# A transformer tower on one core: the next unit's mixing ahead of the turn-over, its values ahead of the feed-forward

## The chip, the cores and the metric

The kernel runs on one core of a Trainium2 chip. The metric is the device time of one execution in microseconds. The engines of the core run queues of their own and meet at semaphores: TensorE (PE; its weight loads are PEld), VectorE (DVE), ScalarE (ACT), GpSimd (POOL) and SyncE (SP), which issues DMAs.

## The reference, cut to what matters

64 images are cut into 36 patches each and projected to 256 columns. An attention block with a delta-rule recurrence and a feed-forward follows, then two rounds of a mixture of experts. The change touches only the second half of the attention block:

```
n = layernorm(x, ln1);  v = silu(n @ Wv)            # "values", 8 heads of 128
o = gdn_recurrence(q, k, v, alpha, beta) @ Wo       # "mix", then "out_project"
x = x + o
h = layernorm(x, ln2)                               # "second_norm", "turn_over", "rows_over"
x = x + (gelu(h @ W1 + b1) @ W2 + b2)               # "feed_up", "feed", "feed_down"
```

## The kernel before

The 64 images make 8 units (0 to 7) of 8 images, 288 tokens. The recurrence is rewritten: for each image and head a 36x36 matrix is built and solved (on DVE, in batches of two units), and mixing multiplies the values with it. All products are made with pairs of f16 halves, three matmuls for one. In the profile this stage lies at 386 to 701 us, in `phase_attend`.

For each unit `u` PE goes through these steps; the numbers of matmuls are for one unit.

- `out_project(u)` (L492, 72): reads `ot_h`, `ot_l`, writes banks 6 and 7 of PSUM.
- `feed_down(u - 1)` (L529, 72): reads `at_h`, `at_l` (in the profile `g_gsb`), banks 4 and 5. For `u` of 0, `values(1)` stands here.
- `turn_over(u)` (L500, 6 transposes): waits for `n_tok` (in the profile `bproj`), banks 6 and 7.
- `mix(u + 1)` (L480, 72): 8 heads over banks 0 to 3, so heads 4 to 7 wait until ACT and DVE have taken heads 0 to 3.
- `feed_up(u)` (L517, 48): 8 products over banks 0 to 3; needs `ht_h` and `ht_l` (`qk_hi`, `qk_lo`). The last four wait for ACT's `a_act`.
- `values(u + 2)` (L463, 36): 6 products over banks 0 to 3.

The other engines follow with an order of their own, written out by hand, and nothing reorders it:

- ACT: `rows_over(u)` (L616, L620: takes the turned rows, names `wp_hi`, `qk_hi`), `heads(u + 1)` (L610, 8 copies), `feed(u)` (L629 Gelu and L632 copy, 8 each), `values(u + 2)` (L600 Silu and L604 copy, 6 each; the source buffer is `g_qks`, the result is `wall_hi`). Between Gelu and Silu the compiler puts a table load.
- DVE: `residual(u)` (L807, statistics to L801; `pos` is `x2`), `second_norm(u)` (L815), `rows_done(u - 1)` (L831, statistics to L801), `rows_over(u)` (L821), `heads(u + 1)` (L789, 8), `last_norm(u - 1)` (L838), `feed(u)` (L826, 8). Behind that, in four units, stands the work on the last batch of matrices, "the late list": `matrices` behind unit 0 (L755 to L758), 13 columns (L769, L773) behind units 1 and 2 each, and 9 columns with `finish` (L780 to L783) behind unit 3. Its result is needed from unit 6 on.
- POOL: the root for `second_norm(u)` (L678), `residual(u)` (L682, L684), the root for `last_norm(u - 1)` (L678), `values(u + 2)` (L692, 6, the low halves `v_lo`). In unit 0 an `inverse_root` (L674) stands ahead of `values(2)`.
- SP: loads the matrices of a unit into `wbd` once the unit ahead of it is mixed.

`values` has two buffers `vs` between ACT and POOL, so tile `t` on ACT waits for `v_lo` of tile `t - 2`.

Of the kernel before, what the change touches and what calls it, by code (L numbers as in the profile page):

```python
# [18 lines left out]
H, DK = 8, 128  # L19
# [3 lines left out]
UNITS = IMAGES // UNIT_IMAGES  # L23
# [21 lines left out]
ONE = 1  # L45
# [304 lines left out]
def phase_attend(nc, m):  # L350
# [9 lines left out]
    with ExitStack() as own:  # L360
# [36 lines left out]
        FC = F // 128  # L397
        VH = len(GROUPS) * 2
        BANKS = 4
# [5 lines left out]
        def _(pe):  # L405
# [43 lines left out]
            def values(u):  # L449
                for g, (i0, n) in enumerate(GROUPS):  # L450
                    rows = n * SEQ
                    for half in range(2):
                        t = 2 * g + half
                        if t >= BANKS:
                            pe.wait_ge(v_act, ONE + u * VH + t - BANKS + 1)
                        elif u >= 2:
                            pe.wait_ge(a_act, ONE + (u - 2) * FC + FC - BANKS + t + 1)
                        terms = [x for k in range(KD) for x in passes(
# [7 lines left out]
            def mix(u):  # L466
                pe.wait_ge(w_loaded, 128 * u + 128)
                pe.wait_ge(v_hi, ONE + u * VH + VH)
                pe.wait_ge(v_lo, ONE + u * VH + VH)
                for h in range(H):  # L470
                    if h >= BANKS:
                        pe.wait_ge(o_hi, ONE + u * H + h - BANKS + 1)
                        pe.wait_ge(o_lo, ONE + u * H + h - BANKS + 1)
# [30 lines left out]
            def feed_up(u):  # L504
                pe.wait_ge(nt_hi, ONE + u + 1)
                pe.wait_ge(nt_lo, ONE + u + 1)
                for f in range(FC):
                    if f < BANKS and u + 1 < UNITS:
                        pe.wait_ge(o_hi, ONE + (u + 1) * H + H - BANKS + f + 1)
                        pe.wait_ge(o_lo, ONE + (u + 1) * H + H - BANKS + f + 1)  # L510
                    else:
                        pe.wait_ge(a_act, ONE + u * FC + f - BANKS + 1)
# [37 lines left out]
            for u in range(UNITS):  # L550
# [3 lines left out]
                else:  # L554
                    feed_down(u - 1)
                turn_over(u)
                if u + 1 < UNITS:
                    mix(u + 1)
                feed_up(u)
                if u + 2 < UNITS:  # L560
                    values(u + 2)
            feed_down(UNITS - 1)

        @block.scalar
        def _(act):
# [88 lines left out]
            for u in range(UNITS):  # L654
                rows_over(u)
                if u + 1 < UNITS:
                    heads(u + 1)
                feed(u)
                if u + 2 < UNITS:
                    values(u + 2)  # L660

        @block.gpsimd
# [68 lines left out]
        def _(dve):  # L731
# [135 lines left out]
            for u in range(UNITS):  # L867
                residual(u)
                second_norm(u)
                if u >= 1:  # L870
                    rows_done(u - 1)
                rows_over(u)
                if u + 1 < UNITS:
                    heads(u + 1)
                if u >= 1:
# [691 lines left out]
```

## Time and profile before

| | us |
|---|---|
| median of 3 runs | 1378.1 (1377.13 to 1379.73) |
| the profiled execution's own time | 1380.0 |
| its span | 1378.2 |
| PE busy in the span | 1003.4 (73%) |
| DVE, ACT, POOL busy | 830.9, 560.0, 496.3 |
| mean granted clock of PE, in parts of full | 0.853 |

The span is cut below where `out_project` of each unit begins on PE: units 0 to 6 begin at 393.2, 437.9, 474.8, 513.9, 555.4, 595.8 and 632.6 us, and unit 7 at 661.7. In a timeline, a row gives the start, the duration of a run of like instructions, the engine, the line, the operation, the tiles, the shapes and the count, and in brackets how long the engine was idle before it and what ended that. A duration includes the pipeline, so the next instruction can start before it ends. A granted clock of 1.00 is 2.4 GHz, 0.50 is 1.2 GHz.

### The profile page before, as it was taken

Reading aid. Unit: us, or ns where it says so; the run is one execution under the profiler, and the core shown is the slowest. Engines: PE = TensorE matmul, PEld = TensorE weight load, DVE = VectorE, ACT = ScalarE, POOL = GpSimd, SP = SyncE. Lnnn points to the kernel's source line nnn. Section 1 sums busy time; section 2 is a strip of 40 time slices with the busy share of each in tenths; the row PEclk is TensorE's granted clock in tenths of the full one; section 3 lists DMA queues with packets and bytes.
Section 4 is the critical chain, followed back from the end, with each engine's and each line's share of the span. In section 5 each row is a group of like instructions: output and inputs, shape, how many; then the busy total and the mean of one; then the engine's idle time right before and its main releaser. Section 6 shows DMA issues by size and latency. Waiting matters only on the chain. (4 is left out here: it accounts for less than half of the span.)

```text
span 1378.2 us, 24822 instructions
## 1 busy us (share of the span) xinstructions
PE 1003.4 (73%) x8476; PEld 728.5 (53%) x8477; DVE 830.9 (60%) x1998; ACT 560.0 (41%) x1018; POOL 496.3 (36%) x362
## 2 busy tenths in 40 slices
PE   3676977777668998899945059999940629999980
PEld 3674644444357777778734036666620516666650
DVE  2884259696736876854548954444447874444435
ACT  2434855656535645455427713233211102332220
POOL 4441060606246324333116824344312213444430
PEclk9877989899878999999965569999975559999995
DMA  6230120312210000100017501111232201111117
GB/s 214 104 119 1 32 72 22 81 28 75 68 33 11 11 12 11 28 7 7 1 63 205 167 28 56 57 53 57 57 88 69 70 19 47 53 57 58 53 42 206
DMA packets 69809, 84.09 MB, mean 61 GB/s; under 512 B 47584, under 2 KB 52384, under 8 KB 69216
## 3 DMA queue, kind: packets, MB, share of 16 engines
q1 hardware_dynamic: 58016, 47.87, 12.5%
q0 software_dynamic: 8256, 22.56, 5.3%
q10 hardware_dynamic: 3456, 12.58, 3.1%
q8 instruction: 51, 0.84, 0.3%
q14 instruction: 30, 0.25, 0.1%
HBM read 56.45 MB, written 26.53 MB: 60 GB/s over the span
## 5 line engine op out<-in xcount | busy, mean ns | idle before, releaser
L1072 POOL DMA_INDIRECT y_d<-e_ys,e_target x86 | 84.9, 987 | 234.3 <-DVE e_ys L1397 234.3
L1257 ACT ACTIVATE e_gt_h<-ps 128x512 f16<-128x512 f32 x86 | 51.3, 597 | 226.8 <-PE ps L1160 226.8
L1150 PE MATMUL ps<-experts_hi,e_xt_h 128*128 x344 | 131.9, 383 | 0.7 <-ACT e_xt_h L1248 0.4
L1150 PE MATMUL ps<-experts_hi,e_xt_l 128*128 x344 | 131.9, 383 | 0.0
L1150 PE MATMUL ps<-experts_lo,e_xt_h 128*128 x344 | 131.9, 383 | 0.0
L1385 DVE SCALAR_TENSOR_TENSOR e_raw<-ps,e_raw 128x512 f32<-128x512 f32 x86 | 59.5, 692 | 108.8 <-PE ps L1150 108.8
L1063 POOL DMA_INDIRECT e_raw<-zn_d,e_token x86 | 84.2, 979 | 83.5 <-DVE e_target L1364 58.0
L692 POOL TENSOR_TENSOR wall_lo<-g_qks,wall_hi 108x512 f16<-108x512 f32 (+1 forms) x48 | 68.5, 1438 | 121.8 <-ACT wall_hi L604 121.4
L1389 DVE TENSOR_TENSOR e_gt_l<-ps,e_gt_h 128x512 f16<-128x512 f32 x86 | 59.5, 692 | 66.5 <-ACT e_gt_h L1257 66.5
L1170 PE MATMUL ps<-experts_hi,e_gt_h 128*128 x344 | 93.8, 273 | 3.1 <-DVE e_gt_l L1389 3.1
L1170 PE MATMUL ps<-experts_hi,e_gt_l 128*128 x344 | 93.8, 273 | 0.0
L1170 PE MATMUL ps<-experts_lo,e_gt_h 128*128 x344 | 93.8, 273 | 0.0
L741 DVE TENSOR_TENSOR qk_lo<-g_qks,qk_hi 128x576 f16<-128x576 f32 x64 | 51.2, 805 | 67.6 <-ACT qk_hi L582 67.6
L1094 PE MATMUL ps<-ident,e_wide 96*128 96x96 f32 x96 | 19.2, 373 | 83.1 <-DVE e_wide L1289 83.1
L416 PE MATMUL ps<-nt_hi,wall_hi 128*128 128x288 f16 x256 | 76.6, 299 | 0.0
L416 PE MATMUL ps<-nt_hi,wall_lo 128*128 128x288 f16 x256 | 75.8, 296 | 0.0
L416 PE MATMUL ps<-nt_lo,wall_hi 128*128 128x288 f16 x256 | 75.4, 294 | 0.0
L433 PE MATMUL ps<-qk_hi 128*64 128x72 f16 x512 | 36.0, 208 | 52.8 <-issue 49.5
L578 ACT ACTIVATE g_qks<-ps 128x576 f32<-128x576 f32 x64 | 41.5, 648 | 78.4 <-DVE qk_lo L741 54.2
L1252 ACT ACTIVATE e_raw<-ps 128x512 f32<-128x512 f32 x86 | 51.3, 597 | 53.8 <-PE ps L1150 53.8
L1397 DVE TENSOR_SCALAR e_ys<-ps 128x256 f32<-128x256 f32 x86 | 36.5, 425 | 55.4 <-PE ps L1170 55.4
L769 DVE TENSOR_TENSOR g_prod<-g_mask_beta,g_mask_alpha 128x64 f32<-128x64 f32 (+35 forms) x276 | 68.8, 290 | 0.5
(242 smaller groups left out, 3202.2 us busy)
## 6 DMA issues: line engine op xcount, KB each, us to landing
e_raw<-experts_dram ACTq DMA_DIRECT2D x24, 512.0 KB, 3.8
e_wide<-y_d SPq DMA_DIRECT2D x16, 576.0 KB, 4.6
t_xin<-x_dram SPq DMA_DIRECT2D x8, 864.0 KB, 5.9
t_piece<-wall_dram SPq DMA_DIRECT2D x8, 768.0 KB, 4.3
gram_d<-g_gsb SPq DMA_DIRECT2D x128, 40.5 KB
g_gram<-gram_d SPq DMA_DIRECT2D x4, 1296.0 KB, 7.0
zn_d<-e_wide SPq DMA_DIRECT2D x16, 288.0 KB, 2.7
w_d<-g_w_out SPq DMA_DIRECT2D x4, 648.0 KB, 8.5
```

The costliest lines, as they stand in the source:

```text
L416: last = nc.tensor.matmul(m.ps[:, 2 * p + c, 0:UT], a, b, start=(i == 0), stop=(i == len(terms) - 1))
L692: nc.gpsimd.tensor_tensor(v_l[g][0:rows, half * 512:half * 512 + 512], vs[half][0:rows, :], v_h[g][0:rows, half * 512:half * 512 + 512], A ...
L741: nc.vector.tensor_tensor(m.qk_lo[p][:, 0:2 * UT].rearrange("p (c t) -> p c t", c=2), qks[p][:], m.qk_hi[p][:, 0:2 * UT].rearrange("p (c t ...
L769: link(nc.vector.tensor_tensor(share, wt[:, s, s:SEQ].unsqueeze(1).to_broadcast([128, c1 - c0, n]), at[:, c0:c1, s].unsqueeze(2).to_broadc ...
L1063: nc.gpsimd.indirect_dma_start(xs[q % 4][:], None, m.zn_d, bass.IndirectOffsetOnAxis(ap=token[:, q:q + 1], axis=0)).then_inc(gathered[q % ...
L1072: nc.gpsimd.indirect_dma_start(m.y_d, bass.IndirectOffsetOnAxis(ap=target[:, q:q + 1], axis=0), ys[q % 2][:], None).then_inc(scattered[q % ...
L1150: last = nc.tensor.matmul(m.ps[:, 2 * p + c, :], x, w[:, bass.ds(e * (KD * FE) + k * FE, FE)], start=(n == 0), stop=(n == 3 * KD - 1))
L1170: last = nc.tensor.matmul(m.ps[:, Y, 0:D], x, w[:, bass.ds(e * (FE // 128 * D) + f * D, D)], start=(n == 0), stop=(n == 3 * FE // 128 - 1))
L1252: nc.scalar.activation(si[p][:], m.ps[:, 2 * p, :], ACT.Silu, scale=1.0 / WS).then_inc(silu_ready, 1)
L1257: nc.scalar.activation(gt_h[:], m.ps[:, GT, :], ACT.Copy).then_inc(gt_hi, 1)
L1385: nc.vector.scalar_tensor_tensor(g[p][:], m.ps[:, 2 * p + 1, :], 1.0 / WS, si[p][:], ALU.mult, ALU.mult).then_inc(g_ready, 1)
L1389: nc.vector.tensor_tensor(gt_l[:], m.ps[:, GT, :], gt_h[:], ALU.subtract).then_inc(gt_lo, 1)
```

## The change

PE's order within a unit, and with it that of ACT and DVE. POOL and SP keep theirs. On PE `mix(u + 1)` comes ahead of `turn_over(u)`, and `values(u + 2)` comes between `turn_over(u)` and `feed_up(u)`. On ACT `heads(u + 1)` comes ahead of `rows_over(u)`, and `values(u + 2)` ahead of `feed(u)`. On DVE `heads(u + 1)` comes ahead of `rows_done(u - 1)` and `rows_over(u)`. The waits that say when banks 0 to 3 of PSUM are free are set to the new neighbours: `values` waits for the mixing's `o_hi`, `o_lo`, and `feed_up` for `v_act` of the values, its first product for tile 4 and its second for tile 5. Unit 6 has no values to put there, unit 7 neither mixing nor values.

```diff
@@ values, on PE
                         elif u >= 2:
-                            pe.wait_ge(a_act, ONE + (u - 2) * FC + FC - BANKS + t + 1)
+                            pe.wait_ge(o_hi, ONE + (u - 1) * H + H - BANKS + t + 1)
+                            pe.wait_ge(o_lo, ONE + (u - 1) * H + H - BANKS + t + 1)
@@ mix
+                    if h < BANKS and u >= 2:
+                        pe.wait_ge(a_act, ONE + (u - 2) * FC + FC - BANKS + h + 1)
@@ feed_up
-                    if f < BANKS and u + 1 < UNITS:
+                    if f < BANKS and u + 2 < UNITS:
+                        pe.wait_ge(v_act, ONE + (u + 2) * VH + (f + BANKS if f + BANKS < VH else f) + 1)
+                    elif f < BANKS and u + 1 < UNITS:
@@ PE's order
-                turn_over(u)
                 if u + 1 < UNITS:
                     mix(u + 1)
-                feed_up(u)
+                turn_over(u)
                 if u + 2 < UNITS:
                     values(u + 2)
+                feed_up(u)
@@ ACT's order
-                rows_over(u)
                 if u + 1 < UNITS:
                     heads(u + 1)
-                feed(u)
+                rows_over(u)
                 if u + 2 < UNITS:
                     values(u + 2)
+                feed(u)
@@ DVE's order
+                if u + 1 < UNITS:
+                    heads(u + 1)
                 if u >= 1:
                     rows_done(u - 1)
                 rows_over(u)
-                if u + 1 < UNITS:
-                    heads(u + 1)
```

On PE, around `turn_over(5)`, before (the last rows of `feed_down(4)`, the six transposes, the first of `mix(6)`; `ident,bproj` is the turning of `n_tok`):

```order
L529 MATMUL ps<-wall_hi,g_gsb 96x256 x2
L529 MATMUL ps<-wall_lo,g_gsb 96x256
L500 MATMUL ps<-ident,bproj 128x96 [waits mix_n_ready,mix_x2_taken]
L500 MATMUL ps<-ident,bproj 128x96 x5
L480 MATMUL ps<-wbd,wall_hi 128x108 [waits mix_v_lo,mix_v_hi,mix_w_loaded]
L480 MATMUL ps<-wbd,wall_lo 128x108
```

And after, where lines below this place have moved by 3 (L483 is the mixing, L464 the values):

```order
L483 MATMUL ps<-wbd,wall_lo 128x72
L483 MATMUL ps<-wbd,wall_hi 128x72
L503 MATMUL ps<-ident,bproj 128x96 [waits mix_n_ready,mix_x2_taken]
L503 MATMUL ps<-ident,bproj 128x96 x5
L464 MATMUL ps<-wall_hi,nt_hi 108x512 [waits mix_o_lo,mix_o_hi]
L464 MATMUL ps<-wall_hi,nt_lo 108x512
```

The transposes have moved from in front of the mixing to behind it, and the values with a wait for `o_lo`, `o_hi` stand next to them.

On DVE, from `second_norm(5)` on, before:

```order
L815 SCALAR_TENSOR_TENSOR bproj<-pos,mv,rstd 96x256 [waits mix_nt_ready,mix_root_ready]
L815 SCALAR_TENSOR_TENSOR bproj<-pos,mv,rstd 96x256 x2
L831 SCALAR_TENSOR_TENSOR h<-ps,h 96x768 [waits mix_y_ready,mix_h_ready]
L793 MEMSET carry 96x1 [waits mix_y_taken]
L795 BN_STATS stats<-h 96x6 x3
L797 MEMSET carry 96x1 [waits mix_order]
L799 BN_AGGR mv<-stats 96x2 x3
L801 TENSOR_SCALAR vareps<-mv 96x3 [waits mix_order]
L821 TENSOR_TENSOR qk_lo<-wp_hi,qk_hi 128x576 [waits mix_nt_hi]
L789 SCALAR_TENSOR_TENSOR g_ot_l<-ps,g_ot_h 128x288 [waits mix_o_hi] x8
L838 SCALAR_TENSOR_TENSOR n<-h,mv,rstd 96x256 [waits mix_root_ready]
```

And after (L794 is `heads`, L836 `rows_done`, L826 `rows_over`):

```order
L820 SCALAR_TENSOR_TENSOR bproj<-pos,mv,rstd 96x256 [waits mix_nt_ready,mix_root_ready]
L820 SCALAR_TENSOR_TENSOR bproj<-pos,mv,rstd 96x256 x2
L794 SCALAR_TENSOR_TENSOR g_ot_l<-ps,g_ot_h 128x288 [waits mix_o_hi] x8
L836 SCALAR_TENSOR_TENSOR h<-ps,h 96x768 [waits mix_y_ready,mix_h_ready]
L798 MEMSET carry 96x1 [waits mix_y_taken]
L800 BN_STATS stats<-h 96x6 x3
L802 MEMSET carry 96x1 [waits mix_order]
L804 BN_AGGR mv<-stats 96x2 x3
L806 TENSOR_SCALAR vareps<-mv 96x3 [waits mix_order]
L826 TENSOR_TENSOR qk_lo<-wp_hi,qk_hi 128x576 [waits mix_nt_hi]
L843 SCALAR_TENSOR_TENSOR n<-h,mv,rstd 96x256 [waits mix_root_ready]
```

The eight `heads` have moved ahead of `rows_done` and `rows_over`; they still stand behind `second_norm`.

On ACT, from `rows_over(5)` to the first Gelu of `feed(5)`, before:

```order
L616 ACTIVATE wp_hi<-ps,ln 128x288 [waits mix_nt_lo,mix_nt_ready]
L616 ACTIVATE wp_hi<-ps,ln 128x288
L620 ACTIVATE qk_hi<-wp_hi 128x576 [waits mix_a_ready,mix_nt_scaled]
L610 ACTIVATE g_ot_h<-ps 128x288 [waits mix_o_ready,mix_wo_ready]
L610 ACTIVATE g_ot_h<-ps 128x288 [waits mix_o_ready] x7
L629 ACT_TABLE_LOAD [waits mix_a_lo,mix_a_ready]
L629 ACTIVATE g_sq<-ps,b 128x288 [waits mix_y_ready]
L632 ACTIVATE g_gsb<-g_sq 128x288 [waits mix_a_act]
```

And after, from the end of `heads(6)` on (L605 and L609 are `values(7)`, whose five other tiles follow, and then the load for Gelu):

```order
L615 ACTIVATE g_ot_h<-ps 128x288 [waits mix_o_ready] x7
L621 ACTIVATE wp_hi<-ps,ln 128x288 [waits mix_nt_lo,mix_nt_ready]
L621 ACTIVATE wp_hi<-ps,ln 128x288
L625 ACTIVATE qk_hi<-wp_hi 128x576 [waits mix_a_ready,mix_nt_scaled]
L605 ACT_TABLE_LOAD [waits mix_v_lo]
L605 ACTIVATE g_qks<-ps 108x512 [waits mix_v_ready]
L609 ACTIVATE wall_hi<-g_qks 108x512 [waits mix_o_ready,mix_v_act]
```

Twelve instructions of `values` and a table load now stand between `rows_over` and `feed`. Over the whole queue the table loads go from 35 to 33, since the Silu of unit 2's values follows that of unit 1's, and units 6 and 7 have only Gelu.

## Rows read from the trace of the kernel before

**Rows 1.** Busy times by window, one unit each: us, PE, PEld, DVE, ACT, POOL, granted clock

```profile
393.20:437.90 44.70, 37.36 (x271) 28.26 (x272) 24.49 (x32) 24.39 (x47) 24.95 (x15) 0.85 0.10 16
437.90:474.80 36.90, 35.00 (x307) 29.25 (x306) 25.90 (x69) 21.80 (x43) 15.24 (x12) 0.95 0.07 11
474.80:513.90 39.10, 36.38 (x307) 30.37 (x306) 31.90 (x91) 19.60 (x39) 11.82 (x9) 0.91 0.06 10
513.90:555.40 41.50, 36.81 (x308) 30.92 (x307) 30.75 (x93) 21.88 (x43) 21.91 (x12) 0.92 0.06 9
555.40:595.80 40.40, 36.32 (x308) 30.34 (x307) 28.72 (x66) 21.16 (x42) 12.50 (x11) 0.92 0.10 26
595.80:632.60 36.80, 34.95 (x308) 29.41 (x307) 18.18 (x43) 20.92 (x42) 12.87 (x11) 0.95 0.06 10
632.60:661.70 29.10, 27.25 (x271) 24.86 (x270) 16.40 (x40) 14.07 (x30) 10.68 (x9) 0.94 0.01 1
```

**Rows 2.** Timeline of PE, unit 5: start, us, line, operation, count, [idle before, releaser]

```profile
611.91 0.69 PE L500 MATMUL ps<-ident,bproj 96*128 96x96 f32 x6 [0.27 <-DVE bproj L815]
...
615.73 0.21 PE L480 MATMUL ps<-wbd,wall_hi 108*128 108x108 f16 x1 [1.58 <-ACT g_ot_h L610]
...
624.79 0.38 PE L463 MATMUL ps<-wall_hi,nt_hi 128*108 128x512 f16 x1
```

**Rows 3.** Timeline of ACT, unit 5, and values of unit 7

```profile
612.64 1.07 ACT L616 ACTIVATE wp_hi<-ps,ln 128x288 f32<-128x288 f32 x2 [12.79 <-PE ps L500]
613.74 0.68 ACT L620 ACTIVATE qk_hi<-wp_hi 128x576 f16<-128x576 f32 x1
...
619.44 1.28 ACT L629 ACT_TABLE_LOAD   x1 [1.06 <-PE ps L517]
620.74 0.50 ACT L629 ACTIVATE g_sq<-ps,b 128x288 f32<-128x288 f32 x1
...
631.66 0.60 ACT L600 ACTIVATE g_qks<-ps 108x512 f32<-108x512 f32 x1 [0.18 <-POOL wall_lo L692]
...
636.01 0.63 ACT L604 ACTIVATE wall_hi<-g_qks 72x512 f16<-72x512 f32 x1
```

**Rows 4.** Timeline of DVE, unit 5

```profile
603.83 0.95 DVE L807 SCALAR_TENSOR_TENSOR pos<-ps,n 96x768 f32<-96x768 f32 x1 [12.37 <-PE ps L492]
...
611.76 0.95 DVE L831 SCALAR_TENSOR_TENSOR h<-ps,h 96x768 f32<-96x768 f32 x1
...
614.21 0.17 DVE L801 TENSOR_SCALAR vareps<-mv 96x3 f32<-96x3 f32 x1
...
627.79 0.46 DVE L826 TENSOR_TENSOR g_gsb<-g_sq,g_gsb 128x288 f16<-128x288 f32 x1 [0.40 <-ACT g_gsb L632]
```

**Rows 5.** Timeline of POOL, unit 5

```profile
614.46 1.48 POOL L678 TENSOR_TENSOR rstd<-vareps,minus_half 96x3 f32<-96x3 f32 x1 [3.37 <-DVE vareps L801]
```

**Rows 6.** Windows of the late list on DVE: matrices, first, second, third part with finish

```profile
433.30:440.90 7.60, 7.60 (x50) 5.55 (x49) 7.50 (x4) 5.72 (x9) 5.33 (x3) 1.00 0.01 2
469.70:484.40 14.70, 14.70 (x113) 12.41 (x112) 14.70 (x53) 7.95 (x13) 7.00 (x6) 1.00 0.00 1
509.70:521.60 11.90, 11.90 (x92) 9.96 (x91) 11.90 (x53) 3.20 (x5) 9.69 (x1) 1.00 0.01 2
551.00:566.30 15.30, 15.30 (x123) 13.30 (x121) 15.06 (x39) 8.00 (x13) 7.15 (x6) 1.00 0.00 1
```

**Rows 7.** Timeline of DVE in the first part of the list

```profile
471.98 1.34 DVE L773 TENSOR_TENSOR g_mask_beta<-g_mask_beta,g_prod 128x80 f32<-128x80 f32 x2
```

**Rows 8.** Timelines of PE and POOL, unit 0

```profile
420.04 0.25 PE L480 MATMUL ps<-wbd,wall_hi 108*128 108x108 f16 x1 [4.21 <-DVE g_ot_l L789]
...
421.15 6.13 POOL L674 TENSOR_TENSOR g_rk<-g_norm,minus_half 128x36 f32<-128x36 f32 x1
```

**Rows 9.** Windows with low granted clock: unit 3 behind its turn-over, unit 7 feed-forward

```profile
534.30:541.70 7.40, 7.15 (x82) 6.73 (x83) 5.91 (x19) 4.71 (x11) 0.86 (x1) 0.54 0.01 2
681.60:685.00 3.40, 3.40 (x16) 2.06 (x15) 1.73 (x4) 1.85 (x4) 0.27 (x1) 0.50 0.00 0
```

## The prediction

> **What bounds the kernel now.** I read the windows by unit first [rows 1]: PE is busy for 35 to 37 of the 37 to 41.5 us of units 1 to 5, DVE for 18 to 32, ACT for 20 to 22. So the units go at PE's pace, and a unit can only shrink by PE's idle time and by what the clock takes. All times from here on count from the first `out_project` of their unit. In unit 5, which has no late list, PE waits 0.3 us for `n_tok` and 1.6 us in the middle of the mixing, because ACT does `rows_over` ahead of `heads` and the first half then takes 1.7 us [rows 2]. The clock falls behind such waits: unit 3 has 0.54 over 7.4 us behind its turn-over, unit 7 has 0.50 over 3.4 us [rows 9]. That is what the change goes for. The question is what ACT and DVE do with their new order, so their chains come next.
>
> **An ordinary unit, after.** `out_project` and `feed_down` end at 15.8, as now. DVE has the result of `out_project` at 8.0 and has written `n_tok` at 16.0, 8.0 us later [rows 4]; nothing of that moves.
> - Mixing: first half 15.7 to 17.4. `heads` now stands first on ACT and, on DVE, right behind `second_norm`, which is done at 16.0. The first head is taken at about 17.2, so the second half goes on and ends at 19.0. The wait of 1.6 us is gone.
> - Turn-over: 19.0 to 19.6. ACT starts `rows_over` 0.7 us behind the first transpose and is done 1.8 us later [rows 2, 3]: 21.5.
> - PE does `values` in 7.8 us (624.8 to 632.6) [rows 1, 2] and could start `feed_up` at 27.4.
> - ACT: the load, 1.28 us, and two tiles, until about 25. Tile 2 needs POOL's `v_lo` of tile 0. POOL does the last root first, and that waits for `rows_done`, which on DVE now stands behind the eight `heads` (done at 20.1) and takes 2.6 us (611.76 to 614.38) [rows 4]: 22.8. Root 1.5 us [rows 5]: 24.3. One `v_lo` is 7.00 / 6 = 1.17 us [rows 6]: 25.5. From the start of tile 2 to the end of the last copy ACT takes 5.0 us (631.66 to 636.64) [rows 3]: 30.6. The Silu of tile 4 is done two copies of 0.63 and a Silu of 0.60 ahead of that: 28.8.
> - `feed_up` waits for that Silu by the new `v_act` wait, so it begins at 28.8, not 27.4. **This is the new wait.** Its second half waits for the first Gelu: 30.6 plus 1.3 for the load and 0.5 = 32.4. From the end of the first Gelu to the end of `feed_up` PE took 3.5 us in unit 5 (621.24 to 624.79) [rows 2, 3]: 35.9. That is the new length of a unit, against 36.8.
>
> So the mixing gives 1.6 us, and the chain through ACT, which had `out_project` as cover for `values` and now has the whole of heads, rows, values, a load and Gelu between mixing and `feed_up`, takes most of it back: **-0.9 us**. Both table loads of a unit lie on this chain. The row shows 1.30 us from the start of the load to the start of the Gelu behind it [rows 3]. The Trainium skill (ScalarE: Activation LUTs, What ACT_TABLE_LOAD costs) puts a switch at about 2.66 us, drain included. By that figure each of units 1 to 5 would be 2.7 us longer, 13.6 in all, and the estimate would be some 1402 us; the row speaks against it, and I give it no chance of its own.
>
> **The units with the late list.** DVE's `feed` ends 7.0 us behind the first Gelu (621.24 to 628.25) [rows 3, 4]. Before, the list started 4 us ahead of the next `out_project` (628.2 against 632.6). After, `feed` ends at 32.4 + 7.0 = 39.4, which is 3.5 into the next unit. If the list ends at F, `n_tok` is there at F + 8.0, the first head is taken 0.5 later, and the mixing ends 1.65 behind that, instead of at 19.0: a delay of F - 8.9. In the old order only the turn-over waited there; now `heads`, and so the second half of the mixing, stands behind `second_norm`.
> How long is the list? Before, it meets POOL's `v_lo`: the first part has 6 of them in its 14.7 us, the third too, the second only one that gave way [rows 6]. Two of DVE's instructions took 1.34 us beside one [rows 7], and two take 11.9 / 26 = 0.46 in the second part, whose columns are larger; a meeting costs 0.9 to 1.0. After, POOL is done with `values` at about 32, ahead of the list. So 6 x 1.0 goes from the first and the third: 8.7, 11.9, 9.5, and the matrices keep 7.5.
> - Unit 1: F = 3.5 + 7.5 = 11.0, delay 2.1, length 38.0 against 36.9: +1.1.
> - Unit 2: F = 12.2, delay 3.3, 39.2 against 39.1: +0.1.
> - Unit 3: F = 15.4, delay 6.5, 42.4 against 41.5: +0.9.
> - Unit 4: F = 13.0, delay 4.1, 40.0 against 40.4: -0.4.
> - Unit 5: -0.9, from above.
>
> **The ends.** Unit 0: in its mixing PE waits 4.2 us, until 420.0 on the span's clock, for DVE's `heads`, which stand behind `rows_over` [rows 8]; after, `heads` come first, and that wait goes. But `values(2)` on POOL stands behind the `inverse_root` of 6.13 us, until 427.3 [rows 8]. Tile 0's low half comes at 428.4, tile 4's Silu at 431.7, the last copy at 433.5, the first Gelu at 435.3, and unit 1 begins at 438.8 instead of 437.9: +0.9. The 4.2 us vanish in front of a queue that has not moved. Unit 6: no values are left to cover `rows_over`. DVE's comes behind `rows_done` at 23.6; PE waits from 19.6, 4.0 us, and then 5.9 us of `feed_up`: 29.5 against 29.1, +0.4. Unit 7 keeps its order: 0.
> Sum without the clock: 0.9 + 1.1 + 0.1 + 0.9 - 0.4 - 0.9 + 0.4 = **+2.1 us**.
>
> **The clock.** The units of before carry their low stretches in their lengths; my sums of after do not, and its waits are not shorter: 3.7 us ahead of `feed_up` in unit 0, 1.5 to 6.5 in the middle of the mixing in units 1 to 4, 1.4 ahead of `feed_up` in unit 5, 4.0 in unit 6. A stretch as in unit 3 now falls on `values`, where PE is needed at full pace: some 2.7 us lost, of which 1.4 would have been waited anyway, so 1.3 in each of units 1 to 4. Before, much of such a stretch lay in the mixing and in `feed_up`, where PE waited for others in any case. I take 0.9 for unit 5 (half a stretch of 3.4 is 1.7, about half of it hidden), 1.7 for unit 6 (half of 3.4, as in unit 7), 1.0 for unit 0. Bounds: 0, and twice these. Together 5.2 + 0.9 + 1.7 + 1.0 = **+8.8 us**.
>
> Sum: 2.1 + 8.8 = 10.9. On the profiled execution that is a span of 1389.1 (own time 1380.0 + 10.9 = 1390.9); the median of the runs lies 1.9 below that execution's own time, so 1378.1 + 10.9 = 1389.0 us. Everything behind this stage only shifts.
>
> **The rivals.**
> - Only the waits count, and the clock costs no more than before: 1378.1 + 2.1 = 1380.2 us. For it: before, the clock fell in every unit too. Against it: the low stretch moves from waiting work to `values`.
> - The other side: faster. One mechanism: DVE is free by 8.9 in units 1 to 4, so the mixing runs through, as unit 5's. The delays of 2.1 + 3.3 + 6.5 + 4.1 = 16.0 us go: 1378.1 + 2.1 - 16.0 = 1364 us, or 1371 with some 7 us of clock. It decides at F = 8.9. For it: the list gets rid of POOL. Against it: the list would have to start at 0.2 instead of 3.5 even for the first part, and it hangs on the first Gelu behind the six values.
> - The clock falls twice in a unit, behind the mixing and again behind the wait ahead of `feed_up`, and takes `out_project` too, 1.7 us in each of five units: 1389.0 + 8.5 = 1397.5 us.
>
> **How the numbers follow.** Chances: 55% for the forecast, 17% for the first rival, 10% for the faster one, 18% for the clock falling twice. The first rival is at +2.1 us, within 0.2% (2.8 us, about what a measurement of this kernel can tell from no change); the forecast and the last are slower: 73% slower, 17% the same, 10% faster. The range leaves out the faster case and the far part of the last one: 1379 to 1396 us.
>
> **What would show each step.** PE's idle time in the middle of the mixing is near 0 in unit 5 and 2 to 6.5 us in units 1 to 4, released by DVE; the first row of `feed_up` waits about 1.4 us for ACT's Silu in unit 5; the first part of the list shrinks from 14.7 to about 8.7 us; unit 1 begins near 439 in the span; units last 38, 39, 42, 40 and 36 us plus the clock's share; `feed_up` of unit 6 waits 4 us. The prediction is wrong if DVE's list ends early enough for the mixing, if POOL's `v_lo` come at another pace, or if the granted clock over `values` stays at 1.00.

## The result and the profile after

The changed kernel takes **1386.55 us** (median of 5 runs, 1384.14 to 1387.98) against 1378.1 before: the ratio is 1.0058, with a 95% interval of 1.0043 to 1.0073, so it is 5.9 to 10.1 us slower. The profiled execution took 1385.92 us with a span of 1384.2, which is 5.9 and 6.0 us more than the profiled one of before. From here the accounting by unit explains these 6.0 us, and the medians say 8.45.

The page of the profile after, its span and its busy times:

```profile
span 1384.2 us, 24826 instructions
...
PE 1002.6 (72%) x8476; PEld 725.2 (52%) x8477; DVE 816.3 (59%) x1998; ACT 560.1 (40%) x1016; POOL 485.4 (35%) x362
```

Windows of units 0 to 6 of the kernel after, from one first `out_project` to the next (columns as in [rows 1]: us, PE, PEld, DVE, ACT, POOL, granted clock, DMA share, GB/s):

```profile
392.50:438.90 46.40, 38.35 (x270) 28.67 (x271) 13.38 (x27) 25.32 (x48) 29.07 (x19) 0.85 0.09 15
438.90:475.80 36.90, 35.11 (x308) 29.02 (x307) 25.57 (x46) 21.13 (x42) 13.07 (x10) 0.95 0.06 11
475.80:514.90 39.10, 35.75 (x309) 29.24 (x308) 27.11 (x95) 20.53 (x39) 12.98 (x10) 0.96 0.06 10
514.90:559.00 44.10, 36.89 (x309) 30.27 (x307) 30.84 (x96) 21.51 (x42) 12.97 (x10) 0.88 0.05 9
559.00:600.60 41.60, 36.43 (x308) 30.04 (x306) 28.10 (x81) 21.41 (x42) 12.97 (x10) 0.92 0.09 25
600.60:636.60 36.00, 34.11 (x309) 28.10 (x308) 19.92 (x44) 21.60 (x42) 13.08 (x10) 1.00 0.06 10
636.60:667.50 30.90, 27.21 (x272) 24.88 (x271) 18.68 (x46) 13.33 (x32) 5.79 (x4) 0.94 0.01 2
```

These rows answer to [rows 1]. Read to a hundredth, the units last 46.4, 36.9, 39.1, 44.1, 41.7, 35.9, 30.9 and, for unit 7, 39.2 us; before they lasted 44.7, 37.0, 39.1, 41.4, 40.4, 36.8, 29.1 and 39.4. So in this pair of traces the loss sits in unit 0 (+1.7), unit 3 (+2.6), unit 4 (+1.3) and unit 6 (+1.8); unit 5 gained 0.9, unit 7 gained 0.2, and units 1 and 2 hardly moved. The +1.7 of unit 0 is not certain: in two later traces whose unit 0 is that of the kernel before (without the list, and with the residual moved) it lasted 46.96 and 47.02 us at a clock of 0.83, and not 44.7 at 0.85. That is +6.2 in all for the stage, which began 0.7 earlier, and 0.5 came behind it: 6.0. PE is still the busiest engine in every window, and DVE does in unit 2 27.1 us of work where it needed 31.9: its list no longer meets POOL.

PE's longest waits after, from its timeline (start, us, line, operation, count, [idle before, releaser]), in the order of units 0 to 6:

```profile
430.77 0.40 PE L522 MATMUL ps<-qk_hi,wall_hi 128*128 128x288 f16 x1 [4.22 <-ACT g_qks L605]
...
467.82 0.28 PE L522 MATMUL ps<-qk_hi,wall_hi 128*128 128x288 f16 x1 [1.49 <-ACT g_qks L605]
...
495.66 0.21 PE L483 MATMUL ps<-wbd,wall_hi 108*128 108x108 f16 x1 [2.39 <-DVE g_ot_l L794]
...
538.73 0.25 PE L483 MATMUL ps<-wbd,wall_hi 108*128 108x108 f16 x1 [6.40 <-DVE g_ot_l L794]
...
580.39 0.25 PE L483 MATMUL ps<-wbd,wall_hi 108*128 108x108 f16 x1 [4.00 <-DVE g_ot_l L794]
...
629.55 0.28 PE L522 MATMUL ps<-qk_hi,wall_hi 128*128 128x288 f16 x1 [1.50 <-ACT g_qks L605]
...
659.90 0.28 PE L522 MATMUL ps<-qk_hi,wall_hi 128*128 128x288 f16 x1 [3.69 <-issue]
```

L522 is the first product of `feed_up`, L483 the first one of the second half of the mixing. There are the two kinds of wait that the prediction set up: ahead of `feed_up` for ACT's Silu (L605), 1.50 us in unit 5, where 1.4 was forecast, and in the middle of the mixing for DVE's `heads` (L794), 2.39, 6.40 and 4.00 us in units 2, 3 and 4. Unit 1 has no such wait in its mixing; a delay of 2.1 had been forecast there.

The late list on DVE after: matrices, first, second and third part, which answer to [rows 6]:

```profile
441.20:447.10 5.90, 5.90 (x56) 5.90 (x55) 5.83 (x4) 0.00 (x0) 0.00 (x0) 1.00 0.00 0
478.40:487.20 8.80, 8.80 (x84) 8.80 (x82) 8.80 (x53) 0.00 (x0) 0.00 (x0) 1.00 0.01 2
518.40:530.30 11.90, 11.90 (x112) 11.90 (x111) 11.90 (x54) 0.00 (x0) 0.00 (x0) 1.00 0.00 1
562.50:572.00 9.50, 9.50 (x90) 9.50 (x88) 9.26 (x39) 0.00 (x0) 0.00 (x0) 1.00 0.01 2
```

POOL is busy for 0.00 us in all four, as forecast: the list meets nobody now. The parts last 8.8, 11.9 and 9.5 us; 8.7, 11.9 and 9.5 had been forecast. The matrices take 5.90 us and not 7.5: [rows 6] had 5.33 us of POOL in that window too, with three instructions, and I had taken the meeting out of two parts and left it in the matrices.

ACT in unit 5 after, where heads, rows, values and the feed-forward follow each other:

```profile
617.00 3.20 ACT L615 ACTIVATE g_ot_h<-ps 128x288 f16<-128x288 f32 x8 [13.13 <-PE ps L483]
...
621.42 0.68 ACT L625 ACTIVATE qk_hi<-wp_hi 128x576 f16<-128x576 f32 x1
622.12 1.28 ACT L605 ACT_TABLE_LOAD   x1
...
626.22 0.60 ACT L605 ACTIVATE g_qks<-ps 108x512 f32<-108x512 f32 x1 [0.39 <-POOL wall_lo L697]
...
630.72 0.63 ACT L609 ACTIVATE wall_hi<-g_qks 72x512 f16<-72x512 f32 x1
631.37 1.28 ACT L634 ACT_TABLE_LOAD   x1
632.66 0.50 ACT L634 ACTIVATE g_sq<-ps,b 128x288 f32<-128x288 f32 x1
```

The chain runs as the prediction told it: `rows_over` ends at 622.10, tile 2's Silu waits 0.39 for POOL's `v_lo`, the last copy of values begins at 630.72, and the Gelu's table load stands right behind it. The load is 1.28 us and the start of the Gelu follows 1.3 behind the load's start, as in [rows 3]. The Trainium skill (ScalarE: Activation LUTs, What ACT_TABLE_LOAD costs) gives about 2.66 us with a drain; here the Gelu stands at 632.66, 1.29 us behind the start of its load at 631.37, so the measured 1.3 decides, and it is the figure that added up to the right length.

### The profile page after: what moved, and what is told of

Same layout as the page of the kernel before. It is cut to its first block and busy times, and to the rows that moved or that the text cites. A ratio compares the mean times of both kernels' runs of the same rounds, so it can differ in the third digit from the quotient of the medians.

```text
span 1384.2 us, 24826 instructions
## 1 busy us (share of the span) xinstructions
PE 1002.6 (72%) x8476; PEld 725.2 (52%) x8477; DVE 816.3 (59%) x1998; ACT 560.1 (40%) x1016; POOL 485.4 (35%) x362
## 3 DMA queue, kind: packets, MB, share of 16 engines
q1 hardware_dynamic: 58016, 47.87, 12.2%
## 5 line engine op out<-in xcount | busy, mean ns | idle before, releaser
L683 POOL TENSOR_TENSOR rstd<-vareps,minus_half 96x3 f32<-96x3 f32 x16 | 16.3, 1016 | 210.3 <-DVE vareps L806 210.3
L433 PE MATMUL ps<-qk_hi 128*64 128x72 f16 x512 | 35.5, 206 | 53.1 <-issue 49.9
L831 DVE TENSOR_TENSOR g_gsb<-g_sq,g_gsb 128x288 f16<-128x288 f32 x64 | 29.3, 458 | 73.2 <-ACT g_gsb L637 73.1
L615 ACT ACTIVATE g_ot_h<-ps 128x288 f16<-128x288 f32 x64 | 25.2, 410 | 115.2 <-PE ps L483 114.8
```

Of the source, the lines that this page charges most:

```text
L433: last = nc.tensor.matmul(out, a, b, start=(k == 0), stop=(k == 2))
```

## The experiments

Each kernel was timed against the kernel before on the same chip. The medians of before in the three batches were 1378.12 (the first four kernels), 1378.1 (the next four) and 1379.85 (the last three). Two accounts stood against each other: that the late list, now ahead of `heads` and the second half of the mixing, makes the loss, by its wait and by the clock that falls behind it; and that the new order costs by itself, by the wait ahead of `feed_up` or by one of its two moves. The queue of unit 0 on POOL is a third, smaller piece. Where a kernel is set against the kernel after, the two medians come from different batches.

**Without the late list.** The 35 columns of the list are left out of both kernels, the matrices and the finish stay, and every count of semaphores stays as it was.

```diff
-                    column(SEQ - 1 - i)
+                    skipped(SEQ - 1 - i)        # adds to `order` what column would
```

> The changed kernel with the 35 columns of the late list left out (DVE does none of L774, L778 behind units 1 to 3; matrices and finish stay), so that its output is not the reference's. Theory 1 (the changed kernel loses by the list, which now holds up heads and with them the mixing, beside the ends in units 0 and 6): PE's waits in the middle of the mixing (2.4, 6.4, 4.0 us in units 2, 3, 4) go to 0, and these units shrink from 39.1, 44.1, 41.7 to 36 to 37 us; the time falls by about 15, to 1371 us. Theory 2 (the new wait of feed_up for v_act and the clock make the loss, the list is only in the way by chance): the three units keep more than half of their excess over unit 5, and the time falls by less than 8 us.

> The kernel before with the same 35 columns left out. Both theories: its units 2, 3, 4 shrink from 39.1, 41.4, 40.4 to 36.9 us, in all about 10 us, 1368 us. Theory 1: the changed kernel without the list is 3 to 4 us slower than this one, which is units 0 and 6 (+1.7 and +1.75), less 0.9 in each unit like unit 5. Theory 2: it stays 8 us slower, as with the list.

Measured: the new order 1369.32 us (1367.35 to 1372.95), the old one 1370.27 us (1368.13 to 1373.45), ratios of 0.9937 and 0.9936 to the kernel before. Windows of units 2, 3 and 4 of the new order without the list:

```profile
474.80:510.70 35.90, 34.00 (x308) 27.99 (x307) 19.81 (x44) 21.39 (x42) 13.08 (x10) 1.00 0.07 10
510.70:547.70 37.00, 35.19 (x309) 29.19 (x308) 20.50 (x45) 22.42 (x45) 13.10 (x10) 0.95 0.06 10
547.70:583.60 35.90, 34.00 (x308) 28.00 (x306) 23.05 (x46) 20.44 (x39) 13.08 (x10) 1.00 0.11 29
```

Units 2 and 4 are 35.9 us long, at a clock of 1.00; unit 3 is 37.0. That is unit 5's length in the kernel after, 35.93, which had been forecast from its chain. The list costs 1386.55 - 1369.32 = 17.2 us in the new order and 1378.1 - 1370.27 = 7.8 in the old one. The difference, 9.4 us, is more than the whole change of 8.45; what is left is a gain of about 1 us, smaller than the spread of either set of runs. I had expected the new order to stay 3 to 4 us slower without the list, by the +1.7 and +1.75 of units 0 and 6: that missed. Unit 6 kept its loss (30.88 against 29.18), but unit 0 of the old order lasted 46.96 us this time against 46.16, and units 1 to 5 last 35.9 to 37.0 us in the new order and 35.7 to 37.3 in the old one, 3.3 us less in all. Units 3 and 4 of the old order without the list:

```profile
515.36:552.16 36.80, 34.95 (x307) 29.38 (x306) 21.72 (x46) 21.15 (x42) 13.08 (x11) 0.95 0.07 11
552.16:587.85 35.69, 33.85 (x308) 28.23 (x307) 20.01 (x44) 20.90 (x42) 14.53 (x11) 1.00 0.11 29
```

At a clock of 1.00 the old order's unit lasts 35.69 us and the new order's 35.93. The old order had 0.95 in four of the five units, the new one in one of five. So as measured, with the clock that each of them got, the new order costs nothing by itself, and the account that the order costs by itself is out. At an equal clock it costs 0.2 us in an ordinary unit.

**The root out of the way of POOL's values in unit 0.** In the kernel after, POOL's timeline in unit 0:

```profile
420.11 6.13 POOL L679 TENSOR_TENSOR g_rk<-g_norm,minus_half 128x36 f32<-128x36 f32 x1
426.21 2.26 POOL L697 TENSOR_TENSOR wall_lo<-g_qks,wall_hi 108x512 f16<-108x512 f32 x2
```

The 6.13 us of `inverse_root` stand ahead of `v_lo`, which the forecast took for the reason why the 4.2 us of [rows 8] do not come back. The edit puts the root behind the values:

```diff
-                if u == 0:
-                    inverse_root(LATE, 1)
-                else:
+                if u >= 1:
                     unit_root(last_root(u - 1))
                 if u + 2 < UNITS:
                     values(u + 2)
+                if u == 0:
+                    inverse_root(LATE, 1)
```

> The changed kernel, and on POOL the inverse root of the late batch (6.1 us) behind values(2) instead of ahead of it. Theory 1 (in unit 0 the 3.8 us which mixing gains are lost again because v_lo of values(2) queue behind that root): v_lo of tile 0 starts at about 422 instead of 426.2, PE's wait ahead of feed_up falls from 4.2 us to under 1, unit 0 falls from 46.4 to about 41, unit 1 may give 0.5 back, since the matrices now end later against it; 1381 to 1382 us. Theory 2 (unit 0 is held by the low clock that its idle time left): unit 0 falls by under 2 us.

Measured: 1381.09 us (1379.19 to 1385.47), ratio 1.0021 (1.0005 to 1.0038), 5.5 us less than the kernel after. POOL in unit 0 of this kernel:

```profile
420.92 2.30 POOL L697 TENSOR_TENSOR wall_lo<-g_qks,wall_hi 108x512 f16<-108x512 f32 x2 [1.62 <-ACT wall_hi L609]
...
428.35 6.13 POOL L679 TENSOR_TENSOR g_rk<-g_norm,minus_half 128x36 f32<-128x36 f32 x1
```

`v_lo` of tile 0 runs at 420.92 instead of 426.21, PE's wait of 4.22 us ahead of `feed_up` is gone, and unit 0 lasts 40.7 us instead of 46.4. Unit 2 gives 2.0 back: unit 1 ran at a clock of 1.00 here and was 0.4 shorter, so the list began 3.5 us into unit 2 instead of 2.5, and the mixing waits 3.40 instead of 2.39. So the term of unit 0 is shown, and the queue behind which the 4.2 us had vanished is POOL's.

**Work for PE in place of the wait.** The list's wait has two costs, its own length and the lower clock behind it. Here PE gets 14, 46 and 28 matmuls on a free bank in the middle of the mixing of units 2, 3 and 4, which nobody reads.

```diff
+                    if h == BANKS and u - 1 in FILL:   # FILL = {2: 14, 3: 46, 4: 28}
+                        pe.wait_ge(x2_taken, ONE + u)
+                        for i in range(FILL[u - 1]):
+                            nc.tensor.matmul(m.ps[:, 7, 0:UT], m.wo_hi[:, 0:128], m.nt_hi[:, u, 0, :], start=True, stop=True)
```

> The changed kernel with matmuls that nobody reads, put on PE between head 3 and head 4 of the mixing in units 2, 3 and 4 (14, 46 and 28 of 288 columns, into the bank that turn_over writes later), so that PE is at work while it waits. If the low clock behind this wait is what costs units 2 to 4 the last 0.7, 1.7 and 1.7 us over my count of waits (38.4, 42.4, 40.0), the granted clock over values stays at 1.00 and these units fall to about 38.4, 42.4 and 40.0: 4 us, 1382.5 us. If the low stretch is hidden by the wait for ACT, the units stay as they are, within 0.5 us each.

Measured: 1382.89 us (1379.38 to 1387.55), ratio 1.0029 (1.0014 to 1.0043), 3.7 us less than after. The stretch of `values` in units 3 and 4, first of the kernel after:

```profile
542.70:551.40 8.70, 8.70 (x37) 4.60 (x35) 5.24 (x15) 8.02 (x13) 5.18 (x5) 0.89 0.24 38
584.40:592.80 8.40, 8.40 (x37) 4.45 (x35) 5.20 (x14) 7.79 (x12) 5.04 (x4) 0.93 0.26 41
```

and of the kernel with the added work:

```profile
540.00:547.90 7.90, 7.90 (x39) 4.31 (x36) 6.71 (x16) 7.20 (x12) 4.43 (x4) 1.00 0.28 44
580.00:587.90 7.90, 7.90 (x38) 4.27 (x36) 6.69 (x16) 7.19 (x12) 4.46 (x4) 1.00 0.27 42
```

The same 37 or so matmuls take 7.9 us at a clock of 1.00 where they took 8.7 and 8.4 at 0.89 and 0.93. The second half of the mixing begins as late as before, 23.9 and 21.4 us into units 3 and 4, and still the units go from 44.1 and 41.7 to 42.38 and 39.97, which are the lengths that the sum without the clock gives (42.4 and 40.0). Unit 2 was to go to 38.4 and went to 39.4: unit 1 ran at 1.00 and was shorter here, so the list ended later in unit 2, and the second half of its mixing began 20.9 us into the unit instead of 19.8. So the clock's share of units 3 and 4 is 1.7 us each; the rest of their excess is the wait. Part of the slow stretch is hidden: `feed_up` waits 1.49 and 1.50 us for ACT here, and 0.41 and 0.76 in the kernel after.

**Half of the change: the mixing alone.** `mix` and `heads` are in front of the turn-over, `values` stand behind `feed_up` as before.

```diff
                 if u + 1 < UNITS:
                     mix(u + 1)
                 turn_over(u)
+                feed_up(u)
                 if u + 2 < UNITS:
                     values(u + 2)
-                feed_up(u)
```

> One half of the change alone: mix(u + 1) ahead of turn_over(u), with heads first on ACT and DVE, but feed_up and feed still ahead of values(u + 2), as before. Theory 1: feed_up now waits for rows_over on DVE, 4 us in every unit behind the turn-over, but feed ends ahead of the next out_project again, so the list holds up little. Units 1 and 5 come to 39 (from 37.0 and 36.8), 2, 3, 4 to 40, 39.5, 40.5 (from 39.1, 41.4, 40.4): 1383 to 1386 us. If the list did not matter, the three list units would be 2 us above the kernel before like the others.

Measured: 1384.99 us (1382.6 to 1388.39), ratio 1.0047 (1.0028 to 1.0066). `feed_up` has nothing in front of it now. In unit 5 PE waits until DVE has made the low half of the turned rows (`rows_over`, L840), which stands behind `heads` and `rows_done`:

```profile
623.61 0.75 DVE L840 TENSOR_TENSOR qk_lo<-wp_hi,qk_hi 128x576 f16<-128x576 f32 x1
...
624.46 0.40 PE L524 MATMUL ps<-qk_hi,wall_hi 128*128 128x288 f16 x1 [3.69 <-issue]
```

That is 3.69 us of idle time, as in units 1, 2, 4 and 6; units 0 and 3 have 3.37 and 3.21. ACT had its half ready at 622.59, DVE's comes at 624.36, and `feed_up` starts at 624.46. In return DVE's list starts sooner, and the mixing waits only 0.87, 2.11 and 1.57 us in units 2, 3 and 4. The time is in the forecast span (1383 to 1386), but unit 3 took 41.9 where 39.5 was expected. The two waits trade against each other, and the median cannot be told from that of the whole change.

**The other half: the values alone.** `values` are ahead of `feed_up`, the mixing stands behind the turn-over as before.

```diff
+                turn_over(u)
                 if u + 1 < UNITS:
                     mix(u + 1)
-                turn_over(u)
                 if u + 2 < UNITS:
                     values(u + 2)
                 feed_up(u)
```

> The other half alone: values(u + 2) ahead of feed_up(u) and feed(u), but turn_over(u) and rows_over(u) still ahead of the mixing. Theory 1: this is the half that makes the list late, since feed ends 3.5 us into the next unit. Unit 5 stays at 36.7; the turn-over waits 4 to 7 us in units 2 to 4, which come to 41, 44.5 and 42.5; the time is 1387 to 1391 us, as slow as the whole change or slower. Theory 2 (the mixing ahead of the turn-over is what costs): near the kernel before, within 2 us.

Measured: 1394.09 us (1391.83 to 1400.13), ratio 1.012 (1.0098 to 1.0143). It is the slowest of all, 3 us over the upper end of what I expected. Rows of PE at the turn-over of units 2, 3 and 4:

```profile
496.46 0.36 PE L505 MATMUL ps<-ident,bproj 96*128 96x96 f32 x2 [4.55 <-DVE bproj L834]
...
543.08 0.39 PE L505 MATMUL ps<-ident,bproj 96*128 96x96 f32 x1 [7.58 <-DVE bproj L834]
...
586.37 0.39 PE L505 MATMUL ps<-ident,bproj 96*128 96x96 f32 x1 [5.18 <-DVE bproj L834]
```

The turn-over, which stands ahead of the mixing here, waits for `n_tok` (L834) behind the list. The windows behind these waits, in the columns of [rows 1]:

```profile
495.00:505.20 10.20, 8.48 (x83) 7.51 (x84) 8.58 (x24) 5.99 (x12) 1.50 (x2) 0.59 0.05 7
543.00:556.70 13.70, 13.37 (x106) 10.47 (x106) 7.56 (x22) 10.13 (x19) 3.58 (x4) 0.69 0.16 25
586.00:596.20 10.20, 9.58 (x85) 8.24 (x86) 7.86 (x23) 6.01 (x13) 0.86 (x1) 0.52 0.09 14
```

The clock is 0.52 to 0.69 over 10 to 14 us. The three units are 2.6, 1.2 and 1.3 us longer than expected, and the low clock over mixing and values is what I had put too low. An account in which the place of the mixing makes the list's loss would have had this kernel faster than the whole change; it is 7.5 us slower. The values ahead of `feed_up` push the list into the next unit, and with the mixing in front of the turn-over less of that is seen: 2.39, 6.40 and 4.00 us of wait instead of 4.55, 7.58 and 5.18. Alone the two halves cost 6.9 and 16.0 us, together 8.45: each covers a part of the other's wait.

**Unit 6 in the old order.** Unit 6 has no values to put in front of `feed_up`, and the mixing of unit 7 goes back behind the turn-over.

```diff
-                if u + 1 < UNITS:
+                if u + 1 < UNITS and u != 6:
                     mix(u + 1)
                 turn_over(u)
+                if u == 6:
+                    mix(u + 1)
```

> The changed kernel with the old order in unit 6 alone, where no values are left to cover rows_over: turn_over(6) ahead of mix(7) on PE, rows_over ahead of heads on ACT and DVE. Theory: the wait of 3.7 us ahead of feed_up(6) goes, a wait of 1.6 in the mixing comes, the unit falls from 30.9 to 29.1: 1384.8 us, 1.75 below the changed kernel, which the medians may just tell.

Measured: 1384.7 us (1382.56 to 1389.13), ratio 1.0049 (1.003 to 1.0068), 1.85 less than after, with intervals that overlap. The trace is clearer: unit 6 lasts 27.5 us instead of 30.9, and the wait of 3.69 us ahead of `feed_up` is one of 1.62 in the mixing. Before, the same order took 29.1 at a clock of 0.94 [rows 1], and here the clock over the unit is 1.00.

**The new order only where it pays.** Units 0 and 5 take the new order, where the list stands in nobody's way (the list of unit 0 is only the matrices, unit 5 has none), all others keep the old one; the root of unit 0 is behind the values.

```diff
-                if u + 1 < UNITS:
+                if u not in (0, 5):
+                    turn_over(u)
+                if u + 1 < UNITS:
                     mix(u + 1)
-                turn_over(u)
+                if u in (0, 5):
+                    turn_over(u)
+                else:
+                    feed_up(u)
                 if u + 2 < UNITS:
                     values(u + 2)
-                feed_up(u)
+                if u in (0, 5):
+                    feed_up(u)
```

> A version meant to beat both: the new order in units 0 and 5 alone (no list there to hold up heads), the old one in the others, and POOL's inverse root behind values(2). Theory 1: unit 0 as in the kernel with the root moved, 40.7 (from 44.7); unit 1 about 38, since the matrices come later against it (from 37.0); units 2 to 4 as in the kernel before; unit 5 35.9 (from 36.8); 1374 us. Theory 2 (the new order loses wherever it stands): no faster than 1378.

Measured: 1374.63 us (1372.1 to 1377.94), ratio 0.9971 (0.9956 to 0.9985), 3.5 us faster than before. Unit 0 lasts 40.8 and unit 5 35.75. The turn-over waits 1.70, 1.47, 4.33 and 3.03 us in units 1 to 4: the list is still the largest wait.

**Is it the root alone?** The same move of the root, in the kernel before.

> The kernel before with POOL's inverse root (6.1 us) behind values(2), as a control for the same edit in the changed kernel. Theory 1 (the root costs only where values come ahead of feed_up): ACT reaches values(2) at 432.9 here, when POOL has long been done with the root, so nothing moves: 1378 us, unit 0 44.7. If the root costs by itself, it gains 3 us or more here too.

Measured: 1385.11 us (1382.23 to 1387.9) against 1379.85, ratio 1.004 (1.0025 to 1.0055). I had expected no change, and it is slower by 5.3 us. POOL's timeline in unit 1:

```profile
445.81 6.13 POOL L674 TENSOR_TENSOR g_rk<-g_norm,minus_half 128x36 f32<-128x36 f32 x1
451.91 0.84 POOL L678 TENSOR_TENSOR rstd<-vareps,minus_half 96x3 f32<-96x3 f32 x1
```

In the old order the `values` of unit 2 keep POOL until 445.8. The root then stands ahead of the short L678, the first root of unit 1's `second_norm`, which runs at 451.91 and ran at 448.67 in the kernel before. Unit 1's turn-over waits 3.45 us for it, and the unit is 4.4 us longer. The move gains in the new order because there POOL has idle time behind its values: it was free from 434.5 to 444.6 in the kernel with the root moved. The root has to lie in a gap, and which place is one depends on the order around it.

**POOL's residual away from the second norm.** The list holds PE up by way of `second_norm`, which DVE does behind it. Three instructions of DVE there took 4.35 to 4.37 us in each of units 1 to 5 of the kernel before (in unit 2 those from 487.96 on), and POOL's two additions of `residual`, 1.80 and 1.86 us, ran beside them from 487.90 on:

```profile
487.96 4.36 DVE L815 SCALAR_TENSOR_TENSOR bproj<-pos,mv,rstd 96x256 f32<-96x256 f32 x3 [0.96 <-POOL rstd L678]
...
487.90 1.80 POOL L682 TENSOR_TENSOR h<-h,pos 96x768 f32<-96x768 f32 x1
```

Here POOL does `residual` behind the last root of the unit, when that norm is over.

```diff
-                residual(u)
+                if u == 0:
+                    residual(u)
                 ...
                     unit_root(last_root(u - 1))
+                if u != 0:
+                    residual(u)
```

> The kernel before, and on POOL the residual additions (L682, L684, 3.7 us) of units 1 to 7 behind the last root instead of ahead of it, where they no longer run beside DVE's second_norm. If these two keep each other waiting, second_norm's three instructions fall from 4.4 to 1.3 us as last_norm's do, n_tok comes 3.1 us sooner, and the turn-over's waits of 1.8, 4.4 and 3.0 us in units 2, 3, 4 fall to 0.3, 1.3 and 0.3: 1370 to 1371 us. If second_norm is slow by itself, 1378 us.

Measured: 1370.57 us (1368.77 to 1374.03), ratio 0.9934 (0.9919 to 0.9949). The same three instructions in DVE's timeline of this kernel:

```profile
565.53 1.27 DVE L818 SCALAR_TENSOR_TENSOR bproj<-pos,mv,rstd 96x256 f32<-96x256 f32 x3 [0.97 <-POOL rstd L678]
```

1.27 us instead of 4.36, or 3.1 less on the chain from the list's end to the turn-over, in each unit. Of the turn-over's waits only unit 3's is left, 1.26 us. The Trainium skill (SBUF — State Buffer, SBUF: two separate sides) says of an operation of DVE with two SBUF inputs and one of GpSimd that reads SBUF that whichever starts first gets the shared port pair for the whole instruction and "the other fully blocks". The rows agree: POOL started 0.06 us ahead and kept its 1.80 and 1.86 us, and DVE lost 4.36 - 1.27 = 3.09 us beside these 3.66.

**Both together**, with the new order in units 0 and 5 and the root behind the values; `residual` keeps its old place in these two units.

> The version with the new order in units 0 and 5 and the inverse root behind values(2), and POOL's residual additions behind the last root in all units of the old order (1 to 4, 6, 7). The turn-over's waits of 1.7, 1.5, 4.3, 3.0 us in units 1 to 4 fall by 3.1 each, or to 0.3: 9 us off 1374.6, 1366 us. If second_norm is slow by itself, 1374.6 us.

Measured: 1363.46 us (1360.52 to 1366.7), ratio 0.989 (0.9873 to 0.9906). It beats both kernels: 14.6 us less than before by the first median of before, 16.4 by that of its own batch. Windows of units 2 to 6, from a profiled execution of 1360.52 us, 2.9 below the median:

```profile
472.10:507.60 35.50, 33.64 (x308) 28.25 (x306) 29.34 (x91) 19.00 (x38) 11.90 (x9) 1.00 0.07 11
507.60:544.30 36.70, 33.85 (x308) 28.24 (x307) 27.57 (x92) 21.69 (x43) 21.70 (x12) 1.00 0.06 10
544.30:579.80 35.50, 33.80 (x308) 28.22 (x307) 26.51 (x66) 21.08 (x42) 12.91 (x11) 1.00 0.11 29
579.80:615.50 35.70, 33.99 (x307) 27.99 (x306) 18.94 (x39) 20.66 (x40) 17.74 (x15) 1.00 0.07 10
615.50:642.90 27.40, 25.55 (x273) 24.12 (x272) 15.83 (x44) 11.46 (x28) 5.73 (x4) 1.00 0.01 2
```

Units 2 to 6 go at a clock of 1.00, and units 2 and 4 last 35.5 us. Units 0 and 1 had 0.89 and 0.95. I had expected 1366 us.

## Why the prediction came out as it did

The time, 1386.55, is 2.4 us below the forecast of 1389.0 and inside the range, on the slower side, and the waits are where they were forecast, but for unit 1's. The parts came out lower than forecast, and they do not cancel: added up by unit the traces give +6.1 us where 10.9 was forecast. That the medians miss by only 2.4 is in part luck, since they lie 8.45 apart and the profiled executions 6.0.

- **The ordinary unit**: the chain of the new order was right. Unit 5 lasts 35.93 against 35.9, `feed_up` begins at 28.9 (629.55 - 600.63) against 28.8, and the wait ahead of it is 1.50 against 1.4. The reason given for the -0.9 was not: it set a sum at full clock against the 36.8 us of a unit at 0.95 [rows 1]. At 1.00 the old order takes 35.69 us, as the run without the list shows, so the new chain takes back all of the mixing's 1.6 us and 0.2 more. What unit 5 gained is the clock.
- **The list's delay, F - 8.9**: the rule held, its input was wrong in one place. In units 3 and 4, F was 15.4 and 13.0, as forecast, and the mixing waits 6.40 and 4.00 against delays of 6.5 and 4.1. In unit 2, F was 11.4 instead of 12.2, and the wait 2.39 against 3.3.
- **Unit 1 is the step that failed**: "F = 3.5 + 7.5 = 11.0, delay 2.1". The matrices took 5.90 us, because the forecast kept POOL's part of [rows 6] in them. And PE did the first products of `feed_up` of unit 0 at half the clock behind its wait:

```profile
430.77:434.00 3.23, 3.23 (x14) 2.02 (x15) 0.00 (x0) 3.17 (x5) 2.61 (x3) 0.50 0.00 0
```

That put off the start of unit 1, while the list, which follows ACT and not PE, began 2.3 us into the unit. F was 8.2, below 8.9, so the mixing ran through. The delay is 0 and the unit 36.9 long, where 38.0 without the clock and 39.3 with it was forecast. In the kernel with the root moved the list began 3.5 us into unit 1, F was 9.5, and the mixing waited 0.54: there F - 8.9 held. In the same way the list of unit 2 began at 2.5 instead of 3.5 behind a slow `feed_up` of unit 1; where unit 1 ran at 1.00, as with the root moved and with unit 6 in the old order, unit 2's mixing waited 3.40 and 3.39, and 3.3 was forecast. Here the mechanism was right and the size was off by 2.1 us; the faster rival's condition was met, but in one unit, and only by the smallest part of the list.
- **Unit 0**: 46.4 against 45.6 without the clock and 46.6 with it. The root's experiment shows the mechanism: 5.7 us of that unit are the root's. The +0.9 against before rests on one trace of the old unit 0, and others of it lasted 47.0.
- **The clock**: 8.8 us were forecast. Taking the measured delays, the units would last 45.6, 35.9, 38.4, 42.4, 40.0, 35.9 and 29.5 without it; the trace has 0.8, 1.0, 0.7, 1.7, 1.7, 0.0 and 1.4 us more, 7.3 in all. The sum is near, the distribution not: where the wait is 6.4 or 4.0 us it costs 1.7 and not 1.3, which the added matmuls show in units 3 and 4; in unit 5, behind 1.5 us of wait, the clock stayed at 1.00 and the 0.9 put down for it did not come.
- **Unit 6**: a wait of 3.69 us against 4.0, and 30.9 us against 31.2; its undoing gave back 3.4 us in the trace, twice the 1.75 that I expected, since the old order there ran at full clock this time.
- **Unit 7 and the ends**: -0.2 and, in front of and behind the stage, -0.7 and +0.5, for which 0 had been taken.

Without the clock the measured delays make -0.8 us, where +2.1 was forecast: the 2.1 of unit 1 and 0.8 of unit 2 are the difference. With 7.3 us of clock, unit 7's -0.2 and the ends this is +6.1, the profiled pair's 6.0 up to rounding.

This does not make the loss the clock's, because the old order's lengths have their own share of low clock in them. An estimate of it: at full clock an old unit lasts 35.7 us (the run without the list) and as much more as its turn-over waits over 0.26 (1.76, 4.44 and 3.03 us in units 2 to 4 before), and unit 6 lasted 27.5 and 27.75 at 1.00 in two later traces. Units 1 to 6 of before would then last 35.7, 37.2, 39.9, 38.5, 35.7 and 27.6 us, 214.6 in all, where they took 223.9; those of after would last 222.1 and took 228.5. By this estimate the new order adds 7.5 us of waits, and the clock takes 6.4 us of it where it took 9.3 of the old one. The mean granted clock of the whole program says the same: 0.853 before and 0.856 after. So the first rival was added up wrongly. Its condition, that the clock costs no more than before, was met as far as these numbers tell; its 1380.2 us, which is below every run, left the clock's cost out of the new order and kept it in the old. The second fall of the clock in each unit (1397.5) did not come.

What the forecast did not weigh was the list's part as a whole: it is worth 17.2 us in the new order, and it could be had more cheaply. The profile before showed 4.36 us for three instructions of DVE at the list's end, beside POOL's residual, and I read that as the price of the norm and not as a meeting.

The medians differ by 8.45 and the profiled pair by 6.0 because the profiled execution of before was 1.9 us above its median and the one of after 0.6 below; where these 2.5 us lie in the program no trace shows. It is also not shown why the clock stays up in unit 5 of the kernel after, and behind waits of 1.86 us in the last version, but falls behind waits of 0.3 and 1.6 us before. The same unit 1 of the new order, with the same wait of 1.5 us, had 0.95 in the kernel after and 1.00 in the one with added matmuls.

## What to carry to other kernels

When an engine's program is written in another order, list for every engine what stands ahead of the instruction that others wait for, since each gain ends at the first queue that did not move: here at POOL's root in unit 0, ACT's Silu in every unit and DVE's list in units 2 to 4. Look for the longest of those queues first: moving 3.7 us of POOL's additions away from three DVE instructions gave 9 us, more than any order of PE's that was tried. Before a unit of one version is set against a unit of another, look at the granted clock of both: 35.69 and 36.80 us were the same work at 1.00 and 0.95. And weigh a wait by what stands behind it: of the low clock that follows, the part that falls on work ahead of another wait is hidden, as 1.1 and 0.7 us were in units 3 and 4, and the rest, 1.7 us each, is paid.

## What the hardware did that I had not expected

- DVE's three instructions of `second_norm` take 1.27 us alone and 4.36 beside POOL's additions, and the matrices' two large products take 1.51 us each instead of 2.28 and 2.35 beside `v_lo`. Who gives way is not fixed: in the second part of the list of before it is POOL whose one `v_lo` takes 9.69 us of the window [rows 6], where DVE had one short instruction right behind the other, and L678, the root that stands behind it on POOL, then comes so late that unit 3's norm waits 4.54 us for it in the DVE timeline of before.
- The granted clock is not a matter of the length of a wait alone. After, unit 5 with a wait of 1.50 us ran at 1.00, and so did units 2 to 6 of the last version with waits of 1.86 in the mixing, while the unit 5 of before had 0.95 [rows 1]. Behind waits of 4.6 to 7.6 us the clock was at 0.52 to 0.69 over 10 to 14 us, in the version with the values alone.
- Medians of the kernel before in the three batches were 1378.12, 1378.1 and 1379.85 us, so 1.7 us between batches is nothing to argue from.
